# Reordering the last three slots of a fused layer's software pipeline, and splitting the last power instruction

## The edit

In slots 16 to 18: the rank matmuls stand on TensorE ahead of the transposes back; in slot 16 the subtraction that ends the adapters' values moves from GpSimd to VectorE, VectorE computes chunk 5's slot numbers ahead of the residual addition and of the statistics of chunk 7, and GpSimd issues two of chunk 5's four scatters ahead of r_scale, the other two behind it. The normalisation of chunk 7 counts up a semaphore for each block, and each block is transposed when it is there, into another bank. For the last chunk of each layer the power over 128x8 becomes two over 128x4, with the product for the bias between them. The fillers of a slot go from 14 to 4 in slot 16 and from 14 to 8 in slots 17 and 18.

```diff
--- before.py
+++ after.py
@@ -242,8 +242,8 @@
         m_ready, m_saved, m_leaky, m_squared = sem("m_ready", 3), sem("m_saved", 3), sem("m_leaky", 3), sem("m_squared", 3)
         mo_ready, moT_saved, mback_ready, xa_done = sem("mo_ready"), sem("moT_saved"), sem("mback_ready"), sem("xa_done")
 
-        bn_r, stat_r, rstd_r, inv_steps = sem("bn_r", 4), sem("stat_r"), sem("rstd_r", 2), sem("inv_steps", 2)
-        numbered, normed_r, ynT_r, xnT_saved = sem("numbered"), sem("normed_r"), sem("ynT_r"), sem("xnT_saved")
+        bn_r, stat_r, rstd_r, inv_steps = sem("bn_r", 4), sem("stat_r"), sem("rstd_r", 3), sem("inv_steps", 2)
+        numbered, normed_r, ynT_r, xnT_saved = sem("numbered"), sem("normed_r", T), sem("ynT_r"), sem("xnT_saved")
         aff_ready, top1_steps, alpha_arg, alpha_tanh, alpha_ready = (
             sem("aff_ready"), sem("top1_steps", 6), sem("alpha_arg"), sem("alpha_tanh"), sem("alpha_ready"))
         rank_ready, rank_read, row_steps, rows_ready = (
@@ -590,6 +590,14 @@
                     n = s.r_pre
                     if n is None:
                         return
+                    if s.m >= MAINS:
+                        pe.wait_ge(*xnT_saved(n - 1))
+                        pe.wait_ge(*u_masked(MAINS - 1))
+                        for t in range(T):
+                            pe.wait_ge(*normed_r(n, t + 1))
+                            last = tr(bank[BPRE][:, rows(t)], yn4[n % 4][:, t, :], ident[:, :])
+                        last.then_inc(ynT_r.sem, 1)
+                        return
                     pe.wait_ge(*normed_r(n))
                     if s.a_norm is not None:
                         pe.wait_ge(*z_ready(s.a_norm))
@@ -615,7 +623,7 @@
                     pe.wait_ge(*top1_steps(n))
                     if s.a_down is not None:
                         pe.wait_ge(*xa_done(s.a_down))
-                    if s.r_pre is not None:
+                    if s.r_pre is not None and s.m < MAINS:
                         pe.wait_ge(*xnT_saved(s.r_pre))
                     p = n % 2
                     mm(bank[BSIDE][:, 0:(T + 1) * E], lower_bf[:, :], oh1[p][:, :, :].rearrange("p t e -> p (t e)"),
@@ -674,18 +682,18 @@
                 value_sum()
                 a_back()
                 h(1, 3)
-                fill(2)
                 r_aff()
                 h(3, 3)
                 a_out()
                 h(1, 4); h(3, 4)
-                fill(4)
+                fill(2 if s.m == MAINS else 6)
                 lora_out()
                 a_out_back()
                 h(1, 5)
                 mask(0)
                 h(3, 5)
-                fill(2)
+                if s.m >= MAINS:
+                    r_rank()
                 back()
                 a_mid_T()
                 fill(2)
@@ -705,8 +713,8 @@
                 down(g, 1)
                 a_gate(1)
                 a_mid(2)
-                fill(4)
-                r_rank()
+                if s.m < MAINS:
+                    r_rank()
                 h(1, 8)
                 if q != 0 and s.a_gate is not None:
                     up(1)
@@ -1107,7 +1115,9 @@
                 mask(0)
                 a_mid_T()
                 r_alpha(s.r_sort)
-                r_T(s.r_pre, BSIDE)
+                if s.m > MAINS:
+                    r_norm(s.r_pre)
+                r_T(s.r_pre, BPRE if s.m >= MAINS else BSIDE)
                 mask(1)
                 silu(6)
                 sums_high(g, 1)
@@ -1126,19 +1136,16 @@
                 a_norm(1)
                 sums_high(g, 2)
                 a_square(s.a_up, 0)
-                if s.m >= MAINS:
-                    r_norm(s.r_stat)
 
             def r_norm(n):
                 if n is None:
                     return
-                act.wait_ge(*rstd_r(n))
+                act.wait_ge(*rstd_r(n, 2))
                 if n == 0:
                     act.wait_ge(rows_zeroed.sem, 16 * (NROWS // P // ZROWS))
                 act.wait_ge(*scattered[n % 4](n // 4 - 1))
                 for t in range(T):
-                    last = af(yn4[n % 4][:, t, :], xc(n)[:, t, :], ACT.Identity, bias=nb_r[:, t:t + 1], scale=sc_r[n % 2][:, 3, t:t + 1])
-                last.then_inc(normed_r.sem, 1)
+                    af(yn4[n % 4][:, t, :], xc(n)[:, t, :], ACT.Identity, bias=nb_r[:, t:t + 1], scale=sc_r[n % 2][:, 3, t:t + 1]).then_inc(normed_r.sem, 1)
 
             def r_T(n, b):
                 if n is None:
@@ -1381,6 +1388,9 @@
                     dve.wait_ge(*v_ready(l))
                     dve.wait_ge(*r_ready(l - 1))
                     v.tensor_tensor(r2[:, :], bank[BV][:, :], mT1[l % 2][:, :], ALU.mult).then_inc(r_done.sem, 1)
+                    if s.m == MAINS:
+                        dve.wait_ge(*r_done(l))
+                        v.tensor_tensor(r1[:, :], r2[:, :], r1[:, :], ALU.subtract).then_inc(r_ready.sem, 1)
 
                 def f_add():
                     if l is None:
@@ -1475,7 +1485,10 @@
                 r_top1(s.r_sort)
                 slot_ratio()
                 act(4)
-                r_factors(s.r_pre)
+                if s.m == MAINS:
+                    r_rows(s.r_sort, BSIDE)
+                else:
+                    r_factors(s.r_pre)
                 a_add()
                 act(5)
                 f_add()
@@ -1483,13 +1496,16 @@
                 a_stats()
                 act(6)
                 r_stats(s.r_stat, xf_done, NCH)
+                if s.m == MAINS:
+                    r_factors(s.r_pre)
                 a_leaky(0)
                 masked(0)
                 act(7)
                 masked(1)
                 act(8)
                 a_leaky(1)
-                r_rows(s.r_sort, BSIDE)
+                if s.m != MAINS:
+                    r_rows(s.r_sort, BSIDE)
                 a_scans()
                 first_values()
                 a_leaky(2)
@@ -1786,7 +1802,7 @@
                         pool.tensor_tensor(out=dst[1], in0=w, in1=dst[0].bitcast(F32), op=ALU.subtract).then_inc(weight_rest.sem, 1)
 
                 def values():
-                    if l is None:
+                    if l is None or s.m == MAINS:
                         return
                     pool.wait_ge(*r_done(l))
                     pool.tensor_tensor(out=r1[:, :], in0=r2[:, :], in1=r1[:, :], op=ALU.subtract).then_inc(r_ready.sem, 1)
@@ -1878,6 +1894,8 @@
                 if s.m <= MAINS:
                     r_scatter(lane(s.m - 12, NCH))
                 values()
+                if s.m == MAINS:
+                    r_scatter(s.r_sort, range(2))
                 a_sum()
                 a_mid_scale()
                 sum_weights_low()
@@ -1896,27 +1914,32 @@
                 sums_low(g, 2)
                 a_product()
                 if s.m >= MAINS:
-                    r_scatter(s.r_sort)
+                    r_scatter(s.r_sort, range(2 if s.m == MAINS else 0, T))
 
             def r_scale(n):
                 if n is None:
                     return
-                sc = sc_r[n % 2]
+                sc, last = sc_r[n % 2], n % NCH == NCH - 1
                 pool.wait_ge(*stat_r(n))
-                pool.tensor_tensor(sc[:, 2:4, :], sc[:, 0:2, :], neghalf[:, :].rearrange("p (k t) -> p k t", t=T), ALU.pow
-                                   ).then_inc(rstd_r.sem, 1)
+                if last:
+                    pool.tensor_tensor(sc[:, 3, :], sc[:, 1, :], neghalf[:, 0:T], ALU.pow).then_inc(rstd_r.sem, 1)
+                else:
+                    pool.tensor_tensor(sc[:, 2:4, :], sc[:, 0:2, :], neghalf[:, :].rearrange("p (k t) -> p k t", t=T), ALU.pow
+                                       ).then_inc(rstd_r.sem, 1)
                 pool.wait_ge(*rstd_r(n, 1))
                 pool.wait_ge(*normed_r(n - 1))
-                pool.tensor_tensor(nb_r[:, :], sc[:, 3, :], mv_r[n % 2][:, :], ALU.mult).then_inc(rstd_r.sem, 1)
-
-            def r_scatter(n):
+                pool.tensor_tensor(nb_r[:, :], sc[:, 3, :], mv_r[n % 2][:, :], ALU.mult).then_inc(rstd_r.sem, 1 if last else 2)
+                if last:
+                    pool.tensor_tensor(sc[:, 2, :], sc[:, 0, :], neghalf[:, 0:T], ALU.pow).then_inc(rstd_r.sem, 1)
+
+            def r_scatter(n, blocks=range(T)):
                 if n is None:
                     return
                 pool.wait_ge(*rows_ready(n))
                 pool.wait_ge(*numbered(n))
                 pool.wait_ge(*normed_r(n))
                 pool.wait_ge(*alpha_ready(n))
-                for t in range(T):
+                for t in blocks:
                     pool.indirect_dma_start(rows_in[:, :], bass.IndirectOffsetOnAxis(slot_i[n % 4][:, t:t + 1], 0), yw[n % 4][:, t, :], None
                                             ).then_inc(scattered[n % 4].sem, 16)
```

## What the kernel has to compute

```python
x = x + 0.5 * L0_ffn(layernorm(x))     # mixture with rank-16 adapters, 8 experts, top 2, F = 512
x = x + L0_attn(layernorm(x))          # gated scan, then a small MLP
x = x + 0.5 * L0_ffn(layernorm(x))
x = x + 0.5 * L1_ffn(layernorm(x))     # routed FFN, top 1 of 8 experts
x = x + L1_attn(layernorm(x))
x = x + 0.5 * L1_ffn(layernorm(x))

def L1_ffn(v):                          # v is the normalised x, [4096, 128]
    aff = v @ centroids.T
    eid = argmax(aff)
    alpha = sigmoid(sum(v * centroids[eid]))
    xn = (v - mean(v)) * rsqrt(var(v) + eps)
    xln = xn * ln_g[eid] + ln_b[eid]
    for e in range(8):
        ffn += onehot[:, e] * (relu(xln @ w1[e] + b1[e]) @ w2[e] + b2[e])
    return v + alpha * ffn
```

## Baseline

| | before |
|---|---|
| median of 3 runs | 973.28 us |
| the profiled execution: time, span | 970.89 us, 969.1 us |
| PE busy | 919.5 us (95%) |
| DVE busy | 685.0 us (71%) |
| POOL busy | 592.3 us (61%) |
| ACT busy | 555.7 us (57%) |
| indirect scatters of rows, POOL line 1920 | x64, 978 ns each |
| last product of the main slots to first tile of the experts (timeline) | 610.6 to 640.8 us |

### One profiled run, no edit

The page is one execution under the profiler, slowest core; times in us unless marked ns, Lnnn a source line. Parts: engine busy times, 40 slices in busy tenths (PEclk is TensorE's granted clock), DMA queues, the critical chain, the costliest instruction groups (busy, mean ns, idle before and its releaser), DMA issues. The chain is left out here.

```text
span 969.1 us, 17609 instructions
## 1 busy us (share of the span) xinstructions
PE 919.5 (95%) x5060; PEld 698.9 (72%) x5067; DVE 685.0 (71%) x2098; ACT 555.7 (57%) x1255; POOL 592.3 (61%) x565
## 2 busy tenths in 40 slices
PE   6999999999999999999999999889998999989996
PEld 3777777777777767777767776568994676658996
DVE  5657678888888797888898787474542567665553
ACT  4444655766757577674664443135663676635663
POOL 5678868868577586776867876544441244552443
PEclk8899999999999999999999999999999999999999
DMA  6890000000000000000000000435544000005552
GB/s 182 356 404 2 1 1 1 1 1 1 1 1 1 1 1 1 2 0 1 12 1 12 13 1 27 146 105 179 180 148 119 2 13 23 24 32 152 179 178 87
DMA packets 39774, 62.74 MB, mean 65 GB/s; under 512 B 7073, under 2 KB 23266, under 8 KB 37504
## 3 DMA queue, kind: packets, MB, share of 16 engines
q1 hardware_dynamic: 35136, 53.08, 16.7%
q0 software_dynamic: 4544, 8.54, 2.6%
HBM read 34.68 MB, written 27.82 MB: 64 GB/s over the span
## 5 line engine op out<-in xcount | busy, mean ns | idle before, releaser
L384 PE MATMUL bank<-split 128*128 128x512 f32 x544 | 244.0, 448 | 5.8 <-POOL split L1816 3.0
L386 PE MATMUL bank<-split 128*128 128x512 f32 x544 | 214.9, 395 | 0.0
L385 PE MATMUL bank<-split 128*128 128x512 f32 x544 | 213.8, 393 | 0.0
L909 ACT ACTIVATE sil<-bank 128x512 f32<-128x512 f32 x128 | 76.0, 594 | 147.2 <-PE bank L386 146.7
L384 PEld LDWEIGHTS bank<-split 128*128 128x128 f32 x544 | 103.0, 189 | 36.0 <-issue 10.4
L385 PEld LDWEIGHTS bank<-split 128*128 128x128 f32 x544 | 103.4, 190 | 26.3 <-issue 10.5
L1295 DVE TENSOR_TENSOR act<-bank,sil 128x512 f32<-128x512 f32 x128 | 87.7, 685 | 48.3 <-PE bank L386 25.4
L386 PEld LDWEIGHTS bank<-split 128*128 128x128 f32 x544 | 102.9, 189 | 23.8
L1772 POOL TENSOR_TENSOR act<-act 128x512 f32<-128x512 f32 x64 | 88.6, 1384 | 27.9 <-DVE act L1301 27.7
L1778 POOL TENSOR_TENSOR split<-act,split 128x512 fp32r<-128x512 f32 x64 | 89.7, 1403 | 16.5 <-ACT split L976 16.2
L735 PE MATMUL bank<-xlT,e 128*128 128x128 f32 x624 | 84.2, 278 | 7.8 <-ACT hT_e L1172 4.5
(11 more groups left out here) (314 smaller groups left out, 2010.7 us busy)
## 6 DMA issues: line engine op xcount, KB each, us to landing
e<-e_dram SPq DMA_DIRECT2D x78, 256.0 KB
rows_in<-yw SPq DMA_DIRECT2D x17, 1056.0 KB, 17.9
xin<-rows_in SPq DMA_DIRECT2D x78, 66.0 KB
e<-e_dram SPq DMA_DIRECT2D x4, 512.0 KB, 7.9
x<-rows_out SPq DMA_DIRECT2D x8, 256.0 KB, 4.6
rows_in<-yw,slot_i POOLq DMA_INDIRECT x64, 2.3
rows_out<-ob,ids POOLq DMA_INDIRECT x39
out<-ob,ids POOLq DMA_INDIRECT x39
```

Of the source, the lines that this page charges most:

```text
L384: mm(dst, w[0], m[0], start=start, stop=False, **more)
L385: mm(dst, w[0], m[1], start=False, stop=False, **more)
L386: return mm(dst, w[1], m[0], start=False, stop=stop, **more)
L909: af(sil[(k - 1) % 2][:, :], bank[BH1[STEPS[k - 1][0] % 2]][:, :], ACT.Silu).then_inc(silu_done.sem, 1)
```

## Forecast, written ahead of the run

GpSimd's scatter queue was taken to set the drain's end, VectorE's table chain close behind. About 3.6 us from the queue, 0.2 from first expert tiles and 0.5 from the second layer made 4.3: 969.0 us, range 965.5 to 972.5.

## On the chip

The edit hardly moved the run time (-0.45%).

The changed kernel took 965.83 us (median of 15 runs, 964.54 to 969.0); the kernel before took 971.48 us (median of 15 runs, 967.86 to 973.43). The ratio is 0.9955 with a 95% interval of 0.9944 to 0.9966: 0.45% faster, 4.4 us of 971.5. The two medians alone are 5.65 us apart (a quotient of 0.9942, just outside that interval), so the gain of the whole kernel is known to be about 3 to 6 us and not more closely. The profiled executions have spans of 969.1 and 963.4 us, 5.7 us apart, and not all of that belongs to the change. Here are the windows of the first 48 us, where both kernels run the same code; after the length come the busy times of PE, PEld, DVE, ACT and POOL, then the granted clock, the DMA share and GB/s.

The account below looks back on a forecast made before the run.

Parts of the forecast that it names:

- within 0.5%: Whole kernel: a time change within 0.5% either way, chance 0.54, against 0.41 for faster and 0.05 for slower.
- The scatters set the end, two of them leave the path for 2.5 us: First layer's drain: GpSimd's twelve scatters set the end; two move into idle time ahead of the power, 2.5 us less.
- The pause shrinks by 0.65: GpSimd's queue in the drain: the 0.96 us pause ahead of chunk 6 shrinks to the usual 0.3, gaining 0.65 us.
- The statistics come 0.8 us earlier, since the subtraction is faster on VectorE: Drain: chunk 7's statistics come about 0.8 us earlier because the subtraction runs faster on VectorE.
- Two powers in place of one delay the remaining scatters by 0.35: GpSimd in the drain: two powers of 1.02 us replace one of 1.67, delaying the remaining scatters by 0.35 us.
- The tables don't hold the experts back, and VectorE may give 0.2 more: First expert tiles: chunk 7's rank gains some 4.5 us, so tables don't delay the experts; 0.2 us more possible.
- The fillers taken out help the rank: Chunk 7's rank: removed fillers, earlier normalised rows and block-by-block transposes together bring it some 4.5 us earlier.
- The split power gives about 0.5 in the second layer: Second layer's drain: the split power gives the rows 0.65 us earlier, of which 0.5 is counted.
- The strongest way to the other side: TensorE with fewer fillers: low clock lasts longer or reaches the first expert tiles; ten such us cost about 5.

Follow-up runs that it names:

- only the part that serves the queue: Changed kernel with the split power, block-by-block transposes and filler cuts taken back, early scatters and rank order kept; 968.73 us against 971.19 before, ratio 0.999.

## Afterwards

### Why the prediction was right, and where it missed

The forecast was 969.0 us, within 965.5 to 972.5, as a gain of 4.3 us, with "within 0.5%" the likelier class at 0.54. The measured ratio is 0.9955, a gain of 4.4 us; its interval, 0.9944 to 0.9966, reaches over the border of the class at 0.995. The median of 965.83 lies near the lower end of the range. The level was off because it was subtracted from 973.28, a median of three, and fifteen runs gave 971.48.

That the gain was met so closely is in part luck. All places here are counted, in the profiled executions, from VectorE's multiplication for the last adapter values. The queue of scatters gained 4.32 us where 3.6 were forecast, and the first expert tiles lost 0.55 where 0.2 more were forecast: two errors of about 0.7 us that cancel. The second layer gave 0.44 for 0.5.

**The main cause** of the gain is that two chains that end the first layer's drain both became about 4 us shorter. GpSimd's queue of indirect scatters gates the first expert transpose: its last scatter starts at 21.35 us in place of 25.67, 4.32 earlier, and the first transpose comes 4.28 earlier. The chain from chunk 7's rank through VectorE's tables gates the third expert tile: the rank comes 3.91 us earlier, the tables' last large step 3.72 earlier (27.40 for 31.12), and the tile's first product 3.73 earlier. That product stands 3.92 us behind this step before and 3.91 after, so what was left of the gain by the third tile is the gain of the tables and not of the queue. The queue had to shorten too: with the two early scatters put back, and the wait covered with fillers, the third tile came 2.07 us later though its tables were early.

The queue's 4.32 us are 2.54 for two scatters moved into idle time (putting them back moved the last scatter by 2.44), 1.04 for the power that starts earlier, 0.66 for the pause ahead of chunk 6, and 0.08 between the power and the first scatter. By the third tile 3.73 us were left, and the second layer adds 0.44: 4.17 us. From the multiplication to the end the profiles differ by 4.20 us, and the ratio gives 4.4.

Point by point:

- "The scatters set the end, two of them leave the path for 2.5 us": right for the queue and for the start of the expert stage. The third tile, and with it the tiles behind, moved with the tables, before as well as after.
- "The pause shrinks by 0.65": right; 0.66.
- "The statistics come 0.8 us earlier, since the subtraction is faster on VectorE": 1.04, and for more reasons than the one given. The subtraction took 0.69 us on VectorE against 1.27 on GpSimd, and there it had also stood behind a scatter for 0.5 us after its input was ready. With 14 fillers in every slot again the power started at 7.74 us in place of 7.31, so 0.43 of the 1.04 came from fillers taken out ahead of the adapters' output product. The forecast counted the fillers for the rank alone.
- "Two powers in place of one delay the remaining scatters by 0.35": wrong, and the largest mis-sized term of the queue. With one power again, the first scatter behind it came 0.19 us later than with two, where 0.35 earlier was to be expected. After a short instruction of 0.20 us the scatter starts 0.6 later, after a power of 1.01 us 0.18 later.
- "The tables don't hold the experts back, and VectorE may give 0.2 more": this step failed. The rank came 3.91 us earlier, not 4.5, while the queue gained 4.32. From the first transpose to the third tile's first product it took 4.88 us before and 5.43 after. With 3.4 us of VectorE's work moved away from behind the tables that distance fell to 4.82. The tables thus held the third tile back by 0.06 us before and by 0.6 after.
- "The fillers taken out help the rank": right, by 0.75 us. This is seen only where the granted clock is the same: it was 1.00 from 620 to 625 us in the kernel with 14 fillers in every slot again (rank at 14.71 us) and in the kernel with the few fillers and the two early scatters put back (13.96). The changed kernel (14.78) had 0.66 there. The rest of the earlier rank comes from the order (before, chunk 7's scores waited behind chunk 6's rank) and from the earlier rows; no run separates these two.
- "The split power gives about 0.5 in the second layer": 0.44 from before to after, 0.68 with the power joined again.
- The strongest way to the other side, a low clock that reaches the experts, did not happen: the window from 620 to 625 us has 0.66 before and after, and all from 625 to 700 have 1.00. But in the traced execution of one variant it did, and in another place than the forecast put it. With the two early scatters taken back, the 28 fillers in the wait ended 3.55 us before the scatters, the clock fell to 0.50 for about 10 us, and the whole gain was gone (970.71 against 970.35 us). With 42 fillers in that wait the clock stayed at 1.00 and the third tile came 3.5 us earlier, so in these two profiles such a stretch costs 3.5 and not the 5 of the forecast. The totals show less of it: the two medians are 970.71 and 969.7 us, the ratios 0.9999 and 0.9994. The Trainium skill (TensorE: Matmul & The Clock Gate, "HAM oscillation — how this bites in real kernels") describes a wait for a DMA after which the next products start at the lower clock; this trace agrees, with 0.50 from 640 to 648 us.
- A third chain, which the forecast left out, lies level with the other two: the fillers in the wait start only behind chunk 7's rank, and the first transpose stands behind them. Before, the 28 fillers ended 1.05 us ahead of the last scatter's landing. In the changed kernel 37 run on without a gap that the profile shows. With the two early scatters kept, but the power whole, the transposes as one group and 14 fillers a slot, the first transpose came 2.73 us after its load was issued in place of 2.09, straight behind the fillers. So a fixed number of them is too few when the queue is long and too many when the rank is late.

What stays open: how the gain in the total divides. With the two early scatters put back, the ratio (0.9981 to 1.0017) lies clear of the changed kernel's (0.9944 to 0.9966). With those scatters put back and the wait covered it was 0.9994 (0.9981 to 1.0007); by the two ratios that is a loss of 3.8 us, where its profile shows 2.07. With all fillers back, the power joined, or VectorE's bias work moved, it can't be told from the changed kernel's. The shares above are from one profiled execution each. The first 62 us, in which the granted clock differs from run to run, moved everything behind them by up to 2.2 us (the multiplication stands at 609.13 to 611.35 us in the profiles of the changed kernel and its variants, 547.0 to 547.2 behind the same instruction of the first chunk), and from the third tile to the second layer's first transpose the eight profiles take 92.8 to 95.1 us for the same code. With only the part that serves the queue, the profile showed 3.05 us at the third tile and the ratio was 0.999 (0.9973 to 1.0008). A low stretch of the clock in 620 to 625 us, which the kernel before had and this one had not, may be in those 3.05: two kernels with the same code up to there differ by 1.16 us at the tables' last large step, with and without it.

### What to carry to other kernels

Where one engine issues a row of equal-cost transfers in front of a stage, count them and look for idle time ahead of the chain that delays them: issues that are ready early move there at their full price, here about 1.2 us each. After such a move look at once at the second chain: the tables held the third tile back by 0.06 us before and by 0.6 after, so the next microsecond off the queue is worth nothing without them. And count the fillers in a wait against the wait's new length when its start and its end move apart: too few left a hole of 3.55 us on TensorE, and in that profile the low clock behind it cost 3.5 us more. With 42 in place of 28 the hole was filled, but the last of them held the first transpose back by about 0.3 us.

### What the runs showed of the hardware

- An idle stretch of 3.55 us on TensorE (with the two early scatters put back) was followed by a granted clock of 0.62 and then 0.50 for about 10 us, although nine fillers at once and then the expert tiles followed. With the wait filled, the clock there was 1.00. One idle stretch of 1.05 us in the kernel before (the wait between its 28 and its 9 fillers) was followed by 1.00.
- The clock can differ between executions of the same instructions. Five of the eight profiles (before, after, the power joined, the bias work moved, the wait covered with 42 fillers) have about 3 us at 0.50 between 620.8 and 627.3 us, behind idle stretches of TensorE of 1.13 to 1.33 us; the other three have 1.00 throughout, behind stretches of 0.92 to 1.38. Two kernels that are the same up to the fillers in the wait had 1.00 and 0.66 in the window from 620 to 625 us, and their rank came at 13.96 and 15.08 us.
- An indirect scatter on GpSimd starts 0.18 us after an instruction of 1.01 us, and 0.6 after one of 0.20 us, with all of its inputs ready in both cases. Its preparation seems to overlap the longer instruction; that is inferred from the gaps, no run isolates it.
- The power on GpSimd took 1.67 to 1.69 us in the drain for 8 elements a partition, and 1.01 to 1.10 for 4.
- The clock at the start of the kernel varies from run to run: 0.74 to 0.93 in the first 24 us over the eight profiles. The Trainium skill (TensorE: Matmul & The Clock Gate, "Part 1: The HAM clock gate") says that the point at which the clock rises varies between runs of one kernel; these rows agree.
